# Alternating two stack buffers between self and cross attention in a one-core decoder block, and loading each in halves

**Profile.** One profiled execution on the slowest core, in us unless ns is written; L12 is line 12 of the kernel. 1 busy time (PEld: TensorE's weight loads), 2 busy tenths in 40 slices (PEclk: granted clock), 3 DMA queues, 4 the chain that ended last, 5 costly groups with the idle time before them and its releaser, 6 DMA issues.

```text
span 1305.8 us, 20339 instructions
## 1 busy us (share of the span) xinstructions
PE 1111.2 (85%) x7360; PEld 666.0 (51%) x7360; DVE 785.5 (60%) x1898; ACT 613.9 (47%) x1154; POOL 435.6 (33%) x805
## 2 busy tenths in 40 slices
PE   4395684888989999899989999899989998948967
PEld 2142442555546654566456655566456645634635
DVE  3371572666775677566767677667766667327513
ACT  1052152545564457444664456445745465405433
POOL 3041161343524352333524352434333233302220
PEclk9587796899999999999999999999999999979989
DMA  9506335727254351809082634536090800080000
GB/s 222 60 19 71 59 43 71 101 31 83 32 73 62 52 76 25 106 10 122 1 103 33 86 41 51 85 44 84 15 117 14 102 18 1 22 93 1 18 1 16
DMA packets 50380, 73.97 MB, mean 57 GB/s; under 512 B 6472, under 2 KB 24808, under 8 KB 50281
## 3 DMA queue, kind: packets, MB, share of 16 engines
q1 hardware_dynamic: 50281, 72.68, 40.6%
HBM read 17.45 MB, written 4.19 MB: 17 GB/s over the span
## 4 chain that ended last, share of the span: by engine, by line
PE 58%; DVE 12%; DMA 12%; issue 8%; ACT 7%; POOL 2%; SPq 1%; DVEq 0%; ACTq 0%; POOLq 0%
PE dense L499 14%; PE dense L505 12%; PE pv_out L572 10%; PE scores L558 8%; PE max_scores L540 7%; DVE row_max L773 5%; DMA q_stack_self<-max_rows 3%; DMA q_stack_cross<-max_rows 3%; PE dense L493 3%; PE max_scores L543 3%; DMA q_stack_self<-parts_q 3%; ACT probs L663 2%; ACT inner L688 1%; DMA k_stack_self<-parts_k 1%; DVE rest_k L806 1%
## 5 line engine op out<-in xcount | busy, mean ns | idle before, releaser
L663 ACT ACTIVATE probs<-scores 128x512 f32<-128x512 f32 (+3 forms) x768 | 383.3, 529 | 439.9 <-PE scores L558 435.3
L773 DVE TENSOR_REDUCE row_max<-max_scores 128x1 f32<-128x512 f32 (+6 forms) x1024 | 445.4, 482 | 233.9 <-PE max_scores L543 232.3
L930 POOL TENSOR_SCALAR_AFFINE_SELECT probs<-probs 128x256 f32<-128x256 f32 x512 | 210.7, 431 | 470.9 <-ACT probs L663 470.0
L540 PE MATMUL max_scores<-k_stack_self,q_stack_self 96*128 96x512 bf16 (+3 forms) x512 | 147.8, 317 | 58.2 <-issue 48.3
L540 PE MATMUL max_scores<-k_stack_cross,q_stack_cross 99*128 99x512 bf16 (+3 forms) x512 | 145.3, 311 | 37.8 <-issue 31.4
L558 PE MATMUL scores<-q_stack_cross,k_stack_cross 101*128 101x512 bf16 (+3 forms) x512 | 135.3, 308 | 31.4 <-DMA q_stack_cross<-max_rows 19.8
L558 PE MATMUL scores<-q_stack_self,k_stack_self 98*128 98x512 bf16 (+3 forms) x512 | 136.3, 309 | 18.6 <-ACT probs L663 10.0
L505 PE MATMUL dense<-mlp_w,inner 128*128 128x256 f32 x512 | 124.6, 388 | 8.5 <-DVE rest_k L806 5.1
L499 PE MATMUL dense<-feat_b,fc_w 128*128 128x512 f32 x256 | 124.3, 611 | 3.0 <-ACT rest_k L697 1.1
L505 PEld LDWEIGHTS dense<-mlp_w,inner 128*128 128x128 f32 x512 | 95.4, 192 | 27.4 <-DVE rest_k L806 6.5
L543 PE MATMUL max_scores<-mask_self,ident_b 128*128 128x128 bf16 x512 | 103.6, 228 | 0.0
(11 more groups left out here) (95 smaller groups left out, 1503.8 us busy)
## 6 DMA issues: line engine op xcount, KB each, us to landing
q_stack_self<-parts_q SPq DMA_DIRECT2D x48, 256.0 KB, 9.7
k_stack_self<-parts_k SPq DMA_DIRECT2D x48, 256.0 KB, 15.3
q_stack_cross<-parts_q SPq DMA_DIRECT2D x48, 256.0 KB, 9.1
k_stack_cross<-parts_k SPq DMA_DIRECT2D x48, 256.0 KB, 13.5
x_in<-in_x SPq DMA_DIRECT2D x8, 512.0 KB, 9.7
x_in<-in_ctx SPq DMA_DIRECT2D x8, 512.0 KB, 10.7
hidden<-in_x SPq DMA_DIRECT2D x8, 512.0 KB, 14.6
out_y<-hidden SPq DMA_DIRECT2D x32, 128.0 KB, 1.7
```

The costliest lines, as they stand in the source:

```text
L540: pe.matmul(max_scores[:, bank, c0:c0 + W[q]], q_stack[at.kind][0:rows_, head, q * P:(q + 1) * P], k_stack[at.kind][0:rows_, head, 0:W[q]] ...
L663: nc.scalar.activation(probs[:, head % (2 * GH), c0:c0 + w], scores[:, part % EXP_BANKS, 0:w], ACT.Exp, scale=SCALE).then_inc(exp_done, 1)
L773: last = nc.vector.tensor_reduce(row_max[:, g % 2, c:c + 1], max_scores[:, part % MAX_BANKS, c0:c0 + W[q]], AX.X, ALU.max)
L930: nc.gpsimd.affine_select(out=v, in_=v, compare_op=ALU.is_ge, fill=0.0, base=q0 - kb * P + LAST[at.kind], pattern=[[0, 2], [1, P]], channe ...
```

**Timings so far.**

| what | us |
|---|---|
| median of 3 runs | 1307.58 (1306.89 to 1308.09) |
| the profiled execution, its own time | 1307.52 |
| its span, first to last instruction | 1305.8 |
| TensorE busy in the span | 1111.2 (85%) |
| VectorE, ScalarE, GpSimd busy | 785.5, 613.9, 435.6 |
| mean granted TensorE clock, as a share of full speed | 0.939 |

**Reference program.**

```python
x = layer_norm(hidden_states, ln1_g, ln1_b)
q, k, v = jnp.split(x @ c_attn_w + c_attn_b, 3, axis=-1)
a = _attn_core(split_heads(q), split_heads(k), split_heads(v), causal_bool=True)
hidden_states = merge_heads(a) @ attn_proj_w + attn_proj_b + residual
...
q = layer_norm(hidden_states, lnx_g, lnx_b) @ q_attn_w + q_attn_b
k, v = jnp.split(encoder_hidden_states @ x_kv_w + x_kv_b, 2, axis=-1)
a = _attn_core(split_heads(q), split_heads(k), split_heads(v), extra_bias=scorer_logits, tril_diag2_additive=True)
hidden_states = residual + merge_heads(a) @ x_proj_w + x_proj_b
...
h = jax.nn.gelu(layer_norm(hidden_states, ln2_g, ln2_b) @ fc_w + fc_b, approximate=True)
hidden_states = hidden_states + h @ mlp_proj_w + mlp_proj_b
```

**Change tried.** The two stack pairs and the two value buffers no longer belong to a kind but are taken by turns, `n % 2`; from s1 to c6 that is the same as before, while s0 shares with the cross attentions and c7 with the self attentions. Each stack becomes two buffers of eight heads, each loaded by its own six DMAs of half the size (new order of the projections' columns, so that a half's source is 64 partitions); the load of a first half waits only for the first half of the scores of the attention two before. The constant rows of the cross attention are written later, or copied for c7. The two empty slots go: `M` of s1 and c7 is issued 18 beats ahead, inside the slots of s0 and c6. The table is rewritten: loads stand right behind an `MT` (beats 7, 31, 43), t1, q1, k1 and the stack loads of s1 move ahead of the first scores, k2 of batch 0 into s0, k2 of batch 7 into s7, its q2 early into c6; of the MLP of batch 6 the first matrix moves into c7 and the second behind the last scores, where ma and m had been inside c7.

```diff
 PLAN = {
-    "X": """0:dq2 9:dk2 1:L1 2:ma.3 4:m.3 8:v2.0 9:v2.1 11:t1.0 12:ta2.0 13:ta2.1 14:t1.1 15:p2.0
+    "X": """7:dq2.1< 7:dk2.1< 31:dq1.0 43:dk1.0 1:L1 2:ma.3 4:m.3 8:v2.0 9:v2.1 11:t1.0 12:ta2.0 13:ta2.1 14:t1.1 15:p2.0
...
-    "Y": """0:dq1 9:dk1 0:u.6 0:y.2 0:f.7 0:dR 2:u.7 3:G.3 5:y.3 4:R1 8:v1.0 8:v1.1 11:tc.0 12:ta1.0
+    "Y": """7:dq1.1 7:dk1.1 31:dk2.0 43:dq2.0 0:u.6 0:y.2 0:f.7 0:dR 2:u.7 3:G.3 5:y.3 4:R1 8:v1.0 8:v1.1 11:tc.0 12:ta1.0
...
+    ("Y", -1): """0:dq1.1 0:dk1.1 8:v1.0 8:v1.1 9:L1> 10:t1.0> 11:t1.1> 13:q1.0> 14:q1.1> 33:k1.0> 35:k1.1> 36:dq1.0>
+            38:dk1.0> 38:dq1.1> 38:dk1.1>""",
+    ("X", 0): """0:dR 2:v1.0 3:v1.1 5:tc.0 6:tc.1 10:k2.0 12:k2.1 20:R1 31:dk2.0""",
...
+    ("Y", NB - 1): """0:dk2.1 0:u.6 0:y.2 0:f.7 0:dR 2:u.7 3:G.3 5:y.3 4:R1 8:v2.0> 9:v2.1> 12:ta1.0 13:ta1.1 14:p1.0 15:p1.1 18:tx.0
+            19:tx.1 21:q2.0 22:q2.1 23:dq2.0 23:dq2.1 26:ma.0 28:m.0 35:ma.1 37:m.1 38:ma.2 40:m.2""",
...
+EMPTY = (("Y", 0), ("X", NB))
...
+def beside(slot, like, i, way):
+
+    step = way if slot == ("X" if way < 0 else "Y") else 0
+    there = ("Y" if slot == "X" else "X", like + step, i + step)
+    return beside(*there, way) if there[:2] in EMPTY else there
...
-        q_stack = {k: sb(f"q_stack_{k}", [KALL[k], NH, T], BF16) for k in KALL}
-        k_stack = {k: sb(f"k_stack_{k}", [KALL[k], NH, T], BF16) for k in KALL}
-        v_ones = {k: sb(f"v_ones_{k}", [P, TB, VROW]) for k in KALL}
+        q_stack = [[sb(f"q_stack_{k}{h}", [KALL["cross"], NH // 2, T], BF16) for h in range(2)] for k in range(2)]
+        k_stack = [[sb(f"k_stack_{k}{h}", [KALL["cross"], NH // 2, T], BF16) for h in range(2)] for k in range(2)]
+        v_ones = [sb(f"v_ones_{k}", [P, TB, VROW]) for k in range(2)]
...
-                        if blike > 0:
-                            before = Attn(kind, blike - 1 + (kind == "cross"), b - 1 + (kind == "cross"))
-                            wait(sp, scores_made, (before.n + 1) * BEATS)
+                        wait(sp, scores_made, (n - 1) * BEATS - (BEATS // 2 if part == 0 else 0))
+                        if name == "k2" and part == 1:
+                            rows_for_cross(n)
...
-                                                 src[:, p_].rearrange("p c t -> p (c t)")).then_inc(stack_loaded[name], 16)
+                                                 src[part * P // 2:(part + 1) * P // 2, p_].rearrange("p c t -> p (c t)")).then_inc(stack_loaded[name][part], 16)
...
+                        if part in (0, BEATS // 2):
+                            n = "1" if at.kind == "self" else "2"
+                            for of in ("q" + n, "k" + n):
+                                pe.wait_ge(stack_loaded[of][part // (BEATS // 2)], (at.b + 1) * 6 * 16)
```

More of the change, by code:

```diff
@@ L98 @@
 UNUSUAL = {
[L100 to L106, removed]
@@ L126, in planned @@
         for name in names.split(","):
-            off = -1 if name.endswith("<") else 0
-            name, _, part = name.rstrip("<").partition(".")
+            off = {"<": -1, ">": 1}.get(name[-1], 0)
+            name, _, part = name.rstrip("<>").partition(".")
             off += OFFSET[name]
@@ L159, in attention_of @@
     return Attn("cross", like, i) if 1 <= like <= NB else None
+def beside(slot, like, i, way):
+    step = way if slot == ("X" if way < 0 else "Y") else 0
+    there = ("Y" if slot == "X" else "X", like + step, i + step)
+    return beside(*there, way) if there[:2] in EMPTY else there
 def items(like, i):
-    slots = [("Y", like - 1, i - 1), ("X", like, i), ("Y", like, i), ("X", like + 1, i + 1)]
-    around = [attention_of(*s) for s in slots]
-    for s, slot in ((1, "X"), (2, "Y")):
+    for slot in "XY":
+        around = [attention_of(*at) for at in (beside(slot, like, i, -1), (slot, like, i), beside(slot, like, i, 1))]
         def fixed(name, position, part=None):
-            at, tile = around[s + position // BEATS], position % BEATS
+            at, tile = around[1 + position // BEATS], position % BEATS
             if at is not None:
@@ L175, in items @@
         for beat in range(BEATS):
-            for what in BEAT:
+            for what in BEAT if (slot, like) not in EMPTY else ("plan",):
                 if what in "MS":
@@ L321, in block_kernel @@
         out_stored = sem("out_stored")
-        stack_loaded = {n: sem(f"{n}_stacked") for n in ("q1", "k1", "q2", "k2")}
+        stack_loaded = {n: [sem(f"{n}_stacked_{half}") for half in range(2)] for n in ("q1", "k1", "q2", "k2")}
         max_loaded = sem("max_loaded")
@@ L419, in _ @@
             sp.wait_ge(consts_pool, POOL_CONSTS)
[L420 to L424, removed]
@@ L425, in key_bias_rows @@
-            def key_bias_rows():
-                sp.wait_ge(consts_dve, DVE_CONSTS)
-                for r in range(3):
-                    sp.dma_start(k_stack["cross"][STACK + r:STACK + r + 1, :, :],
-                                 key_parts[0:1, r:r + 1, :].to_broadcast([1, NH, T])).then_inc(bias_rows_loaded, 16)
+            for turn_ in range(2):
+                for half in range(2):
+                    sp.dma_start(k_stack[turn_][half][KMAX["self"]:KALL["self"], :, :],
+                                 signs["minus"][0:2, :].unsqueeze(1).to_broadcast([2, NH // 2, T])
+                                 ).then_inc(const_rows_loaded, 16)
@@ L552, in body @@
                         rows_ = KALL[at.kind]
+                        half, head = head // (NH // 2), head % (NH // 2)
+                        queries, keys = q_stack[at.n % 2][half], k_stack[at.n % 2][half]
                         wait(pe, exp_done, at.n * BEATS + part + 1 - EXP_BANKS)
@@ L681, in body @@
                             for n in "12":
-                                wait(act, stack_loaded[name[0] + n], seen("d" + name[0] + n) * 96)
+                                for half in range(2):
+                                    wait(act, stack_loaded[name[0] + n][half], seen(f"d{name[0]}{n}.{half}") * 96)
                         act.wait_ge(dense_made, made)
@@ L713, in _ @@
         def _(dve):
-            for kind in KALL:
-                nc.vector.memset(v_ones[kind][:], 1.0)
+            for turn_ in range(2):
+                nc.vector.memset(v_ones[turn_][:], 1.0)
             nc.vector.memset(max_parts[:], 0.0)
```

70 lines of the change are left out of this document (49 added, 21 removed), and 2 rows, old and new, of the table OFFSET.

**Outcome.** New time over old: 0.9235, so faster.

The changed kernel takes 1206.94 us (median of 4 runs, 1204.95 to 1209.97) against 1307.24 of the kernel before, run beside it: ratio 0.9235, 95% interval 0.921 to 0.926. 1207 was forecast. The profiled execution took 1205.04 us, its span 1203.3. TensorE is busy for 1089.1 us of it (91%, before 85%), so 80.4 of the 102.5 us that the span lost were its idle time and 22.1 its work, which runs at a higher clock (0.977 for 0.939).

A forecast was written before the change was run, and what follows sets the result against it. TensorE's own work was taken to bound s2 to c5 (94% busy), with long idle stretches at both ends; nine stretch terms sum to 1205 us against 1305.8, plus 1.7 gives 1207, range 1180 to 1240 (own range 1190 to 1224).

The forecast's parts named there:

- the three rivals: Whole kernel: middle gives nothing, 1235 us (0.16); first maxima not held up, 1189 (0.12); half loads cost as whole, 1328 (0.04).
- A half load at 1.15 us: Stack loads: a 128 KB load from 64 partitions costs 1.15 us, by bytes, within bounds of 1.15 to 2.3.
- The slower rival: Stack loads: a half costs as much as a whole, 2.3 us, giving 1328 us; decides from 2.1; chance 0.04.
- Up to s0: Before s0's first score: 62.4 us becomes 84, as s1's 24 half loads stand ahead of the first row maxima.
- s0: First self attention: 88.4 us becomes 55; 40 us of gap and refill go, 6.9 of s1's `M` is new.
- s1: Second self attention: 85.3 us becomes 64; the 19.1 gap before c0 and 4.6 of work go, a 3 us norm wait comes.
- c0: First cross attention: 66.8 us becomes 60; it loses its 5.1 us maxima wait and some low clock behind it.
- The middle: The ten attentions s2 to c5: 708.3 us becomes 680; 28 go, as 14.7 and 6 of waits and 7 of clock dips.
- loads now follow an `MT`: Reason for s2 to c5: twelve halves at beat 7 take 13.8 us, and the next maxima go out at beat 19.
- Nothing else on the path moves here: In s2 to c5: beyond the 28 us of waits and dips nothing changes; doubled issues, 15 us per attention, lie beside 70.
- c6: Cross attention before c7: 115.1 us becomes 64; the 30 beats with a 12.4 gap go, 4.6 of work goes, 3 norm wait comes.
- s7, c7 and the tail: The end: s7 65.3 us becomes 70, c7 54.8 becomes 56, the stretch behind the last score 59.4 becomes 72.

The follow-up runs named there:

- run 5: Changed kernel with the empty slots back and the 24 half loads of s1 and c7 waiting for the last score before them: 1252.57 us, ratio 0.959.
- run 1: Changed kernel with the two empty slots back, stacks of s1 and c7 still loaded during the attention before: 1231.34 us, ratio 0.943.
- run 2: Changed kernel with the middle slots' twelve half loads of beat 7 moved to beat 0, ahead of the maxima: 1232.61 us, ratio 0.9439.
- run 4: Changed kernel with v2 in s1 and c6 moved from beats 8 and 9 to 16 and 17, under the layer norm: 1204.94 us, ratio 0.9229.
- run 6: Changed kernel with 8 instead of 32 matmuls for batch 6's second MLP matrix behind the last score: 1202.08 us, ratio 0.9217.
- run 3: Changed kernel with s1's 24 half loads behind s0's first maxima and k2 of batch 0 at beats 26 and 28: 1204.71 us, ratio 0.9229.
- run 7: Changed kernel with the half loads from s2 to c6 where the whole ones stood before the change, beats 0 and 9: 1212.36 us, ratio 0.9287.
- run 11: Kernel with loads at beats 0 and 9, but from s2 to c6 a first half waits for all scores: 1231.61 us, ratio 0.943.
- run 9: Changed kernel with GpSimd's residual sum R1 moved from beat 4 to beat 7 of slot Y, behind VectorE's cast: 1202.18 us, ratio 0.92.

**Why the prediction was right, step by step.**

**The total and its case are right, several terms were mis-sized.** The likeliest case came, with the time it gave. None of the three rivals came.

**A half load at 1.15 us: right.** By the landings in the trace the 24 halves of s0 land 1.02 us apart (from 25.17 to 48.70), and run 5's twelve let `M` go after 15.5 us, which less a lone 1.9 is 1.13 each; a whole took 2.3. The slower rival would have needed 2.1. A source of 64 partitions thus brings its bytes as fast as one of 128. The rule of the Trainium skill that was weighed for the rival, "SBUF — State Buffer", section "Door 1: The DMA port swizzle" (partitions 0 to 63 reach half of the ports), taken for the source does not set the rate here; 1.02 for 2.3 speaks against it. Taken for the sixteen rows of the destination it leaves the rate of bytes as it was, as measured; but no run changes these rows, so it isn't shown that they set the rate.

**Up to s0: kind right, 9.4 too long.** The wait for `max_rows` came (12.6; at least 15 was forecast). By the landings s0's loads ended at 48.7, not 51.6 (2.9 us), the context load took 2.5 for 3, the 24 halves of s1 took 23.5 for 27.6 (4.1), and the maxima came together with the last of them, not 1.9 behind. This is one execution: in runs 1, 2, 4 and 6, whose edits leave this stretch alone, it took 77.2 to 79.8. Run 3 shows that the wait is worth nothing when taken away: the loads of s1 then hold the second maxima.

**s0: 9.9 too long.** Gap and refill went as forecast. The step that failed is "its scores took 48.0 us": I carried these 48.0 us over with their waits and their clock, and both went. In the kernel before, for the scores alone:

```profile
62.40:110.40 48.00, 42.20 (x277) 21.12 (x277) 29.30 (x77) 28.33 (x56) 19.39 (x41) 0.83 0.05 14
```

TensorE idled for 5.8 us of them, now for 1.7 of the whole stretch, and the granted clock was 0.83 (the 0.77 of the earlier trace rows covers the gap too), now 0.93. An estimate from these rows: 42.2 of work and 6.9 of new `M`, at 0.93 for 0.83, are 43.8, and 1.7 idle make 45.5, for 45.1 measured. Runs 1 and 5 share out what the stretch gave.

**s1: 5.1 too short.** The norm wait was as forecast (2.8 for 3). Two waits that I had put at nothing are there: 2.6 us of c0's first `M` for its queries, whose loads were to land under eight beats, and 1.45 for maxima, together 4.0 of the 5.1.

**c0: 4.1 too long.** The wait of 5.1 went, as forecast (idle time 8.7 before, 3.6 now). Its clock I had mis-sized: it is 1.00 throughout, for 0.90, and TensorE's work fell by 5.8 us, where I had counted 1.7.

**The middle: right size, wrong reason.** 24.2 us came of the 28, with the cross waits gone. But the reason that I gave, "loads now follow an `MT`", isn't needed: in run 7 the loads stand where they stood before, and the middle is faster still; run 11 takes from it only the halved wait of the first halves, which I had put at nothing, and 20.3 us are lost. Half loads with an early first half suffice. The order alone was not tried, and as it stands it can't do without the halved wait: its first halves are issued at beats 31 and 43 of the attention whose scores still read the same buffers, and a wait for all of them would hold SyncE's queue to their end. The dips of the clock behind each cross wait, and their price, are confirmed by run 11. "Nothing else on the path moves here" failed too: with the loads at beat 7 `hidden` arrives earlier (4.5 us into c3, for 11.5 in run 7), GpSimd's sum starts earlier and lies under VectorE's cast, 1.1 us on the path in each of five cross attentions. Without it they take the 65.5 of the forecast (run 9).

**c6: 9.5 too short.** I subtracted tc and k2 but forgot ma and m of batch 5's last part, which slot X8 leaves in front of c7's first scores: 2 x 1.85 = 3.7. TensorE idles 7.3 us, where the forecast comes to 1.8 (the idle time of a cross attention without its wait, as in run 7) and 3 for the norm: 2.5 more. The clock falls behind the norm wait, to 0.977 over the 73.5 us: 1.7. That is 7.9 of the 9.5; the rest is not settled.

**s7, c7 and the tail** came within 3 us. In the tail I had put ma and m at their full 14.8 us, less some 2. Run 6 shows that they are not free, but not wholly additive either: 24 of 32 matmuls less gave 7.0 us, not 11.1, since idle time and a lower clock took part of it back.

**What to carry to other kernels.**

Price a wait that a split relaxes as carefully as the transfers it splits: here letting the first half be overwritten five microseconds early was worth 20 us, and beside it the hand-made order of the loads, which looked like the cure, was worth nothing in the regular slots. When a wait goes, look at what an earlier arrival lets start earlier, on engines off the critical path too, and whether that lies over a short instruction that is on it. When one stretch is cleared, price the rest of it at the clock it will have then, not at the one it had.

**What the hardware showed that was not expected.**

A VectorE cast of 16 elements per partition, 0.17 us alone, took 1.76 us beside a GpSimd sum and ended 0.03 us after it; reductions from PSUM beside the same kind of sum kept their time (0.63 for two). The sum isn't the only one that does it: in run 9 two casts in self attentions took 1.04 us beside three GpSimd selects on `probs`, and ended 0.03 us after the last; TensorE's wait behind each was only 0.25 us.

The granted clock fell to 1.2 GHz behind waits of 1.9 us in run 11's cross attentions, but not behind one of 2.1 in its s2, nor behind the 1.4 to 1.5 us waits in c0 and c7 of the changed kernel. The wait of 2.6 us for c0's queries stands in both kernels: in run 11 the clock fell behind it, in the changed kernel it stayed at full speed. So the length of a wait alone doesn't decide it.
